# Second layer: banks redistributed, a broadcast in four 32-row products, direct output rows, gated values

### What does this kernel compute?

```python
q = (x @ Wq.T).reshape(B, n_seg, H, SEG, DK)      # H 16, SEG 64, DK 64; a head's rows are 4 tokens x 16 chunks
k = (x @ Wk.T).reshape(B, n_seg, H, SEG, DK)
v = (x @ Wv.T).reshape(B, n_seg, H, SEG, DV)
gate = jax.nn.sigmoid(betas)                      # betas (1, H, 1, DV)
def step(carry, seg):
    mem, z = carry
    q, k, v = seg
    sq = jax.nn.elu(q) + 1.0
    sk = jax.nn.elu(k) + 1.0
    z = z + sk.sum(axis=-2, keepdims=True)
    scores = jnp.einsum('bhsd,bhtd->bhst', q, k) * scale
    att_dot = jnp.einsum('bhst,bhtv->bhsv', jax.nn.softmax(scores, axis=-1), v)
    att_mem = jnp.einsum('bhsd,bhdv->bhsv', sq, mem) / jnp.einsum('bhsd,bhdv->bhsv', sq, z)
    mem = mem + jnp.einsum('bhsd,bhsv->bhdv', sk, v)
    att = gate * att_mem + (1.0 - gate) * att_dot
    y = att.reshape(B, SEG, H * DV) @ Wout.T
    return ((mem, z), y)
...
x = x + s * g                                     # s the attention, g silu of the feed-forward
```

### What was edited?

Eight things are changed together.

- `spread_gate` is four products of 32 rows by 64 columns over 256 moving columns each, into banks 6 and 7, in place of one of 128 by 128 over 512 into bank 1. `gate_diag`, `diag_gz` and the identity behind them have half the columns.
- `out_rows_of` has the attention as the stationary operand, so that output rows come out directly; `keep_y` and `turn_back` are gone.
- The values are multiplied by one less the gate as VectorE copies them out of PSUM; `gated` on GpSimd and its tile are gone, and the gate's place holds exp(beta), capped.
- The keys are turned into bank 3 and the attention into bank 0; the fills use banks 1, 0 and 1.
- ScalarE copies keys in the order of queries (`placed` for `placed_keys`), and the tokens of a segment are taken 0, 3 and 2, 1.
- `place_att` comes after the copy of the turned probabilities, not first.
- `vd` has another layout: a store is four DMAs with rows of 64 numbers, in place of one with rows of 512.
- The waits follow the banks; VectorE scales the output rows first in its segment.

```diff
-                    beta ... broadcast to gate_e [P, 520], exp(-beta), + 1, reciprocal, one_less_gate [P, GH, DK]
+                    beta rows to gate_e [P, DK + GH], exp(beta), min ODDS_TOP; one_less_gate [P, DK] = 1 / (1 + gate_e)
...
-        LATER_BANKS = (3, 0, 1)
+        LATER_BANKS = (1, 0, 1)
+        K_TURNED, ATT_TURNED = 3, 0
...
 store_v:
-                    sp.dma_start(vd[...], v_stage[:, i % 2, :]).then_inc(v_stored[i % 2], 16)
+                    for u in range(T4):
+                        sp.dma_start(heads[u, :, f % 2 * CH // 2:(f % 2 + 1) * CH // 2],
+                                     v_stage[u:P:T4, i % 2, :].rearrange("r (c w) -> r c w", w=DK)).then_inc(v_stored[i % 2], 16)
 turn_k:
+                    pe.wait_ge(a.sdiff_done, m + 1)
                     if m:
                         pe.wait_ge(a.sk_done, m)
-                        pe.wait_ge(a.kept_act, ...)
-                    turn(k_t, m, 0, a.k_turned)
+                    turn(k_t, m, K_TURNED, a.k_turned)
 spread_gate:
                     pe.wait_ge(a.diag_done, rows_so_far(m))
-                    pe.wait_ge(a.kept_dve, min(FILLS + m + 1, FILLS * BATCH))
-                    pe.matmul(bank[1], half_ones[:], diag_gz[:].rearrange("p g v -> p (g v)"),
-                              start=True, stop=True).then_inc(a.gb_done, 1)
+                    if rows_so_far(m) > 1:
+                        pe.wait_ge(a.att_mem_done, rows_so_far(m) - 1)
+                    if m >= 3:
+                        pe.wait_ge(a.y_scaled, (m + 1) // 2 - 1)
+                    for q in range(4):
+                        rows_q = slice(q * 32, (q + 1) * 32)
+                        mm = pe.matmul(bank[6 + q % 2][HALVES[q // 2], 0:256], half_ones[rows_q, HALVES[q // 2]],
+                                       diag_gz[rows_q], start=True, stop=True)
+                    mm.then_inc(a.gb_done, 1)
 memory_rows:
-                    pe.wait_ge(a.att_t_done, 4 * m)
-                    if m >= 3:
-                        pe.wait_ge(a.y_scaled, (m + 1) // 2 - 1)
 turn_att:
-                    pe.wait_ge(a.att_done, m + 1)
+                    pe.wait_ge(a.dot_done, m + 1)
+                    pe.wait_ge(a.kept_act, kept_by_act((m + 1) // NSEG + 1, A_SEGMENT * ((m + 1) % NSEG) + 1)
+                               if m + 1 < SEGMENTS - NSEG else 16 * BATCH)
 out_rows_of:
-                        mm = pe.matmul(bank[7][:, 0:P], wo_t[:, c, :],
-                                       att_t[:, i % 2, c].rearrange("p g (m w) -> p m g w", w=2 * T4),
+                        mm = pe.matmul(bank[7][:, 0:P], att_t[:, i % 2, c].rearrange("p m g u -> p (m g u)"), wo_t[:, c, :],
                                        start=(c == 0), stop=(c == CH // 2 - 1))
...
 TensorE's order in a segment:
                     turn_probs(m)
-                    if m >= 4 and m % 2 == 0:
-                        turn_back(m // 2 - 2)
                     if filling:
+                        if m:
+                            pe.wait_ge(a.kept_dve, FILLS + m)
                         fill(b + 1, A_SEGMENT * n)
...
                     if filling:
+                        if m >= 2:
+                            pe.wait_ge(a.att_t_done, 4 * (m - 1))
                         fill(b + 1, A_SEGMENT * n + 1)
...
                     if filling:
-                        pe.wait_ge(a.kept_dve, FILLS + m)
+                        pe.wait_ge(a.kept_act, kept_by_act(b + 1, A_SEGMENT * n))
                         fill(b + 1, A_SEGMENT * n + 2)
 keep_fill:
-                    to = placed_keys(k_t[:, b % 2], f) if what == K else placed(q_t[:, b % 2], f)
+                    to = placed((q_t, k_t)[what][:, b % 2], f)
 ScalarE's order in a segment:
-                    if m >= 2:
-                        place_att(m - 2)
-                    if m >= 4 and m % 2 == 0:
-                        keep_y(m // 2 - 2)
...
                     act.activation(prob1_t[:].rearrange("p j c -> p (j c)"), bank[2], ACT.Copy).then_inc(a.prob_t_done, 1)
+                    if m >= 2:
+                        place_att(m - 2)
                     if filling:
                         keep_fill(b + 1, A_SEGMENT * n)
 GpSimd:
-                def gated(m):
-                    ...
-                    g.tensor_tensor(att[:, m % 2], att_dot[:], one_less_gate[:], ALU.mult)
 keep_v:
-                    v.tensor_copy(v_stage[:, i % 2, :], fill_bank(b, A_SEGMENT * f + 2)).then_inc(a.kept_dve, 1)
+                    v.tensor_tensor(v_stage[:, i % 2, :].rearrange("p (c w) -> p c w", w=DK),
+                                    fill_bank(b, A_SEGMENT * f + 2).rearrange("p (c w) -> p c w", w=DK),
+                                    one_less_gate[:].unsqueeze(1).to_broadcast([P, CH // 2, DK]), ALU.mult).then_inc(a.kept_dve, 1)
 VectorE's order in a segment:
+                    if m >= 4 and m % 2 == 0:
+                        scale_rows(m // 2 - 2)
                     if has_memory(m - 1):
                         scaled_memory(m - 1)
...
                     if m >= 4 and m % 2 == 0:
-                        scale_rows(m // 2 - 2)
                         finish_rows(m // 2 - 2)
```

More of the change, by code:

```diff
@@ L54 @@
 TIE_DOWN = 1.0 - 2.0 ** -24
+ODDS_TOP = 2.0 ** 86
 def program(nc, t):
@@ L73, in program @@
         half_ones = sb("half_ones", [P, P])
-        ident2 = sb("ident2", [P, DK])
+        ident4 = sb("ident4", [P, DK // 2])
         wq_t = sb("wq_t", [P, CH * DK])
@@ L79, in program @@
         gate_col = sb("gate_col", [P, GH])
-        gate_diag = sb("gate_diag", [P, GH, DK])
-        one_less_gate = sb("one_less_gate", [P, GH, DK])
+        gate_diag = sb("gate_diag", [P, GH, DK // 2])
+        one_less_gate = sb("one_less_gate", [P, DK])
         x1_all = sb("x1_all", [P, TILES, DIM])
@@ L174, in program @@
         b1_r = rows[0:EXPERTS * FB, 5856:5984]
-        gate_e = rows[:, 5984:6504]
+        gate_e = rows[:, 5984:5984 + DK + GH]
         w_p = rows[:, 6504:7624]
-        beta_bc = rows[:, 7624:8144]
+        beta_bc = rows[:, 7624:7624 + DK + GH]
         wo_v = wo_r.rearrange("p (c h v) -> p c h v", h=2, v=DK)
@@ L276, in _ @@
                 sp.dma_start(wd_r, t.L1_ffn_w_down).then_inc(load.blocked, 16)
+                beta_rows = t.L1_attn_betas.rearrange("a h b v -> h (a b v)").unsqueeze(1).to_broadcast([HEADS1, T4, DK])
+                for s_ in range(2):
+                    sp.dma_start(beta_bc[s_ * DK:(s_ + 1) * DK, 0:DK], beta_rows).then_inc(load.betas, 16)
                 beta = t.L1_attn_betas.rearrange("a (j k) b v -> k j (a b v)", k=4)
                 for s_ in range(2):
-                    lanes = slice(s_ * DK, (s_ + 1) * DK)
                     for g in range(2):
-                        sp.dma_start(beta_bc[lanes, 0:512].rearrange("p (j g v) -> p g j v", g=2, v=DK)[:, g],
-                                     beta[2 * g + s_].unsqueeze(0).to_broadcast([DK, PAIRS, DK])).then_inc(load.betas, 16)
                         with nc.allow_non_contiguous_dma(reason="1024 numbers, once"):
-                            sp.dma_start(beta_bc[lanes, 512:520].rearrange("p (j g) -> p g j", g=2)[:, g],
-                                         beta[2 * g + (s_ + g) % 2].rearrange("j v -> v j"),
+                            sp.dma_start(beta_bc[s_ * DK:(s_ + 1) * DK, DK:DK + GH].rearrange("p (j g) -> p g j", g=2)[:, g],
+                                         beta[2 * ((s_ + g) % 2) + g].rearrange("j v -> v j"),
                                          allow_slow_non_contiguous=True).then_inc(load.betas, 16)
@@ L327, in _ @@
                 then(g.memset(half_ones[:], 0.0))
-                then(g.memset(ident2[:], 0.0))
                 for s_ in range(2):
@@ L331, in _ @@
                     then(g.memset(half_ones[lanes, lanes], 1.0))
-                    then(g.affine_select(out=ident2[lanes, :], in_=ident2[lanes, :], compare_op=ALU.not_equal, fill=1.0,
-                                         base=0, pattern=[[-1, DK]], channel_multiplier=1))
+                then(g.memset(ident4[:], 0.0))
+                for q in range(4):
+                    lanes = slice(q * 32, (q + 1) * 32)
+                    then(g.affine_select(out=ident4[lanes, :], in_=ident4[lanes, :], compare_op=ALU.not_equal, fill=1.0,
+                                         base=0, pattern=[[-1, 32]], channel_multiplier=1))
                 g.wait_ge(load.slots_zeroed, 16)
@@ L482, in _ @@
                     act.activation(dst, bank[PLAIN_BANKS[n % len(PLAIN_BANKS)]][:, 0:P], ACT.Copy).then_inc(mo.plain_kept, 1)
-                act.wait_ge(load.betas, 128)
-                act.activation(gate_e, beta_bc, ACT.Exp, scale=-1.0).then_inc(mo.gate_exp, 1)
+                act.wait_ge(load.betas, 96)
+                act.activation(gate_e, beta_bc, ACT.Exp).then_inc(mo.gate_exp, 1)
                 for c, (e, cols, _) in enumerate(chunks):
@@ L654, in _ @@
                         v.wait_ge(mo.gate_exp, 1)
```

(56 more changed lines are left out.)

40 lines of the change are left out of this document (9 added, 31 removed).

### Where does the old version spend its time?

How to read it: one execution, slowest core, us unless ns; L and a number is a source line. 1 busy time by engine, 2 the same in 40 slices (tenths; PEclk the granted TensorE clock), 3 DMA queues, 4 the chain that set the end, 5 groups by cost and what they waited for, 6 DMA issues and landing times. The chain is left out here.

```text
span 1427.8 us, 35069 instructions
## 1 busy us (share of the span) xinstructions
PE 1159.6 (81%) x14065; PEld 707.1 (50%) x14065; DVE 902.2 (63%) x2181; ACT 842.5 (59%) x1369; POOL 332.1 (23%) x300
## 2 busy tenths in 40 slices
PE   6539888377797988978866689999999999989876
PEld 5326677122232333323334356666666666666565
DVE  6770141332677866878746458787868787868764
ACT  1204333187777777777741257676767676767653
POOL 3007100102112011110110013333333333333343
PEclk9999999598899899999985799999999999999998
DMA  9201201000000000000000032222222222222210
GB/s 279 74 0 43 75 28 37 1 0 15 8 8 14 0 14 9 5 14 0 15 15 0 22 97 66 65 65 62 64 62 64 58 65 65 65 65 65 56 30 7
DMA packets 120064, 60.64 MB, mean 42 GB/s; under 512 B 77577, under 2 KB 108659, under 8 KB 119921
## 3 DMA queue, kind: packets, MB, share of 16 engines
q1 hardware_dynamic: 117872, 54.92, 13.8%
q0 software_dynamic: 2048, 3.71, 0.9%
HBM read 33.53 MB, written 25.56 MB: 41 GB/s over the span
## 5 line engine op out<-in xcount | busy, mean ns | idle before, releaser
L964 ACT ACTIVATE probs<-ps 128x1024 f32<-128x1024 f32 x256 | 252.9, 1030 | 23.6 <-PE ps L804 23.0
L818 PE MATMUL ps<-probs,v_aug 128*32 128x512 f32 x1024 | 147.8, 651 | 1.4 <-ACT probs L964 1.1
L804 PE MATMUL ps<-qk_t 32*128 32x512 f16 x512 | 97.4, 404 | 44.1 <-ACT probs L964 41.1
L1573 POOL TENSOR_TENSOR att<-att,att_mem 128x512 f32<-128x512 f32 x56 | 71.4, 1275 | 245.3 <-DVE att_mem L1637 245.3
L1567 POOL TENSOR_TENSOR att<-att_dot,one_less_gate 128x512 f32<-128x512 f32 x64 | 84.0, 1312 | 129.0 <-DVE att_dot L1619 129.0
L804 PEld LDWEIGHTS ps<-qk_t 32*128 32x128 f16 x512 | 23.2, 91 | 182.7 <-ACT probs L964 110.3
L497 ACT ACTIVATE x<-ps,b_t 128x512 f32<-128x512 f32 (+2 forms) x88 | 50.3, 585 | 99.2 <-PE ps L443 98.0
L1514 ACT ACTIVATE prob<-prob 128x512 f32<-128x512 f32 x64 | 40.4, 631 | 115.8 <-DVE prob L1608 115.8
L1503 ACT ACTIVATE att_t<-ps 64x256 f32<-64x256 f32 x256 | 96.5, 377 | 13.5 <-PE ps L1422 8.8
L1494 ACT ACTIVATE k_t<-ps 128x512 f32<-128x512 f32 x64 | 67.0, 1046 | 31.2 <-PE ps L1335 30.8
L831 PE MATMUL ps<-wgu_t,xq_t 128*128 128x352 f32 x128 | 55.1, 560 | 23.1 <-DVE ffn_h L1059 21.1
(11 more groups left out here) (276 smaller groups left out, 2528.1 us busy)
## 6 DMA issues: line engine op xcount, KB each, us to landing
vd<-v_stage SPq DMA_DIRECT2D x64, 256.0 KB, 2.0
v_rows<-vd SPq DMA_DIRECT2D x256, 64.0 KB, 2.5
xs<-zeros SPq DMA_DIRECT2D x1, 2240.0 KB, 11.0
rows<-xs SPq DMA_DIRECT2D x7, 320.0 KB, 6.3
ys<-rows SPq DMA_DIRECT2D x7, 320.0 KB, 2.5
x<-in_L_attn_x SPq DMA_DIRECT2D x8, 256.0 KB, 4.3
x_b<-in_L_attn_x SPq DMA_DIRECT2D x8, 256.0 KB, 2.8
out<-x_all SPq DMA_DIRECT2D x32, 64.0 KB, 1.7
```

The source lines that it names most:

```text
L804: mm = pe.matmul(bank[2 * (m % 2) + k], qk_t[rows_j, g, 1, kb * P:(kb + 1) * P], qk_t[rows_j, g, 0, :], start=True, stop=True)
L818: mm = pe.matmul(bank[4][32 * j:32 * j + 32, :], v_aug[:, kb, g * HG + j, :], probs0[:, (m - 1 + j // 2) % 4, j % 2 * TOK:(j % 2 + 1) * TO ...
L964: act.activation(probs0[:, m % 4, :], ps[:, 2 * (m % 2):2 * (m % 2) + 2, :].rearrange("p a n -> p (a n)"), ACT.Exp, scale=SCALE0).then_inc ...
L1573: g.tensor_tensor(att[:, m % 2], att[:, m % 2], att_mem[:], ALU.add).then_inc(a.att_done, 1)
```

### How long did it take before?

| what | us |
|---|---|
| median of three runs | 1433.48 |
| the profiled execution, its own time | 1429.5 |
| its span in the profile | 1427.8 |
| TensorE busy in the span | 1159.6 (81%) |
| VectorE busy | 902.2 (63%) |
| ScalarE busy | 842.5 (59%) |
| GpSimd busy | 332.1 (23%) |
| chain that ended last, TensorE's part | 31% of the span |

### What was expected?

TensorE, busy 93.9 of 100 us, was taken to bound the 56 filled segments: (0.41 - 0.2 + 0.2) x 56 = 23 us, plus about 4 in the last eight; 1433 - 27 = 1406, stated as 1408 us, range 1388 to 1430.

### What happened to the run time?

New time over old: 0.975, so faster.

The changed kernel takes 1395.21 us (median of 4, 1391.78 to 1397.3) against 1431.39 us before (median of 4): ratio 0.975, 95% interval 0.9728 to 0.9772, so 36 us or 2.5% faster. The profiled execution took 1391.78 us, with a span of 1390.1 us.

What follows compares the result with a forecast made beforehand.

Steps and rivals of the forecast that it cites:

- TensorE's saving: In the 56 filled segments, the broadcast drops from 0.86 to 0.5 us; with the turn back, 0.41 us a segment saved.
- The strongest way to slower: Broadcast's four 32-row products run one after another, 1.72 us instead of 0.86; about 1475 us; chance of slower 0.10.
- The removed turn back: On TensorE, turning the output tile back goes away, saving 0.11 us every second segment.
- both counted terms: Filled segments: query fill and broadcast waits cost 0.2 us; shorter key copy and earlier positive part gain 0.2 us.
- the expected wait of the broadcast for the scaled output rows: TensorE's broadcast waits for VectorE's scaling; part of the 0.2 us a segment charged for new waits.
- the mis-sized term: Last eight segments, without fills, are bound by hand-overs; shorter ones should give about 4 us.
- GpSimd's gating was off the path: GpSimd's gating multiply was taken to be off the path; its removal added nothing to the sum.

### Why was the prediction right, and where its steps missed?

The forecast was 1408 us, faster, and the kernel took 1395: right in direction and inside the stated 1388 to 1430. Its sum was 27 us, and 36 were measured.

**The main cause.** The kernel got faster because TensorE, which bounds the 56 segments that also fill the next batch, has less to do and waits less. In those segments 22.5 us were gained. Of these, 15.1 are less busy time of TensorE: the broadcast in 32-row products is about 10 of them (with it alone back as one 128-row product 10.3 us of busy time returned), the turn back about 3 (0.11 us in the chain, 28 times), and some 1.7 go with the granted clock. The other 7.4 us are less idle time: TensorE's waits for the keys' positive part fell from 11.4 to 2.7 us, and its waits for bank 1, 10.3 us, are gone, against about 9 us of new ones. The last stretch, without fills, gave another 13.0 us, about half of it because ScalarE's placements left its chain. With only the broadcast put back the kernel took 1411.0 us and not 1395.2, with only the placements first again 1413.0. That the bank waits went with the moved banks is read from the waits; no run put the banks back.

**TensorE's saving: right in kind, too large in size.** The forecast took 0.36 us off the broadcast, from how far products on separate quarters of the array overlap in the scores. In the chain it went from 0.86 to 0.66 us, 0.20 saved. Eight instructions of 256 columns at 0.215 us are 1.72 us one by one, so the overlap is 2.6 times, near the scores' 2.8; the 0.5 us written down was more than that overlap gives (1.72 / 2.8 is 0.61). The forecast also charged the broadcast to all 56 segments; it runs 48 times in them, because the first segment of a batch has no memory. So this term was 20 us in the sum and about 10 in the kernel. The strongest way to slower, the products one after another at 1.72 us, did not occur. The removed turn back was 0.11 us every second segment in the chain, or 0.05 a segment, as counted.

**The waits: both counted terms were near, and one was left out.** The forecast let new waits (0.2 us a segment) and removed ones (0.2) cancel. The removed wait is that for the keys' positive part: 8.7 us less, 0.16 a segment. The new ones are 3.6 us ahead of the query fill, 2.4 more ahead of the scores and one of 2.7 for values on their way through DRAM, together 8.7 us, again 0.16 (gaps too short for the list of waits grew by some 4 us besides); the expected wait of the broadcast for the scaled output rows did not occur. What the sum put at nothing is the wait of the broadcast for VectorE to empty bank 1, 10.3 us in 19 times before the change and none after. That this gain made up for the broadcast's missing one, so that the filled segments gave 22.5 us against 23 forecast, is luck.

**The last stretch: the mis-sized term.** Four us were forecast for the segments without fills, 13.0 were gained. By the longer pieces of the chain about 3.5 of them go with the granted clock, which no step of the forecast had. About half is ScalarE's order: there nothing covers it, and in the kernel before the four placements stand in the chain ahead of the keys' positive part. The chain of waits of the kernel before (`att_t` is written by the placements, `sk` is the positive part, the last line the new memory):

```profile
1371.32 0.36 ACT att_t L1503
...
1372.51 0.38 ACT att_t L1503
...
1372.92 0.61 ACT sk L1530
...
1373.55 0.64 ACT sk L1532
...
1374.21 0.70 DVE sk L1693
...
1374.95 0.74 PE ps L1400 x32
```

At full clock a pair of these segments takes 16.0 us before (output rows start at 1378.12 and 1394.13) and 14.2 after (1359.55 and 1373.70); the four placements are 1.6 of the 1.8 us. The stretch has four such pairs, which makes 7 of the 13.0 us. With the placements first again 8.9 us returned in this stretch, some 4 of them with a lower clock. The forecast had seen that the positive part comes 1.5 us earlier, but credited it only where TensorE's own work hides most of it.

**"GpSimd's gating was off the path": true of the kernel before, not of the changed one.** Left out of the kernel before alone, it gained nothing (ratio 1.0034), although VectorE's query step fell from 1.38 to 0.68 us: VectorE then only waited longer for TensorE's broadcast, which itself waits for the value copy ahead of that step. In the changed kernel VectorE's scaling of the output rows stands ahead of the broadcast, and a multiply on GpSimd whose product nobody reads made the query step 1.38 us again and cost 15 us (1410.44 against 1395.21): TensorE waited 7.7 us for the scaled rows and 7.5 for the scaled memory. So the gating's removal brought nothing by itself and was needed to keep what the other parts brought. The forecast's argument asked whether anyone waits for GpSimd, and left out that GpSimd makes VectorE slow.

The Trainium skill, "SBUF — State Buffer", section "SBUF: two separate sides", says that VectorE and GpSimd share a pair of ports under an exclusive lock, which a VectorE instruction with two SBUF inputs needs too against a GpSimd one that reads SBUF. The traces agree: the query step, whose both inputs lie in SBUF, ended 0.55 us after GpSimd's multiply ended and took 1.38 us, while the copy from PSUM under the same multiply kept its 0.68 us. As 0.55 us is less than the 0.68 that the step takes alone, the trace does not show that the step stood still for all of the overlap.

**The parts do not add up.** Undone singly, the broadcast, the placements, the gating and the transposed output tile cost 16, 18, 16 and 23 us, 73 in sum and twice the gain. The runs show two reasons. Undoing a part in the changed kernel brings waits that the kernel before never had: with the transposed tile back TensorE's broadcast waits 12.3 us for the scaled rows, and with GpSimd's multiply back it is the two waits above. And shortening one engine's work can leave another in charge, as when the gating alone was left out of the kernel before. The share of each part in the 36 us is not known from these runs; only the gating was tried from the other side.

No run tried the broadcast with all four products in one bank. The Trainium skill, "TensorEngine Tiling (Array Packing)", section "Restrictions and Gotchas", says that different row tiles can't access the same PSUM bank at once. In the changed kernel two of the four row groups share each of banks 6 and 7, in different halves of the partitions, and the eight instructions still overlapped 2.6 times (1.72 us one by one, 0.66 in the chain); whether one bank would be slower no run here shows.

### What carries over to other kernels?

Where several engines are close to the limit, ask of each part of a change not only what it takes off the bound, but whether it keeps a neighbour from becoming the next one; here a part that was worth nothing alone was worth 15 us beside the others. Undo a part with the new waits in place, and you price it in the new kernel only. List the waits of the engine that bounds the stretch over the whole of it, before and after: here that shows a wait of 10.3 us for a bank, which the forecast had not counted. Look for the same instruction at two durations in one kernel: if the longer one overlaps GpSimd and reads twice from SBUF, try to move the GpSimd work into an instruction that already runs; here that was a copy out of PSUM, which took 0.68 us with and without the multiply. Price the stretches without filler work apart, because there an order that TensorE otherwise hides is paid in full, and look at the granted clock before you compare them.

### What did the runs show of the hardware?

- A 128x512 GpSimd multiply of 1.27 us doubled a VectorE instruction with two SBUF inputs from 0.68 to 1.38 us, whether its product was used or not; a VectorE copy from PSUM under the same multiply stayed at 0.68 us, and a reduction from PSUM under another GpSimd multiply at 0.69 us.
- Eight instructions of 256 columns on four 32-row groups and two column halves added 0.66 us to the chain, where four of 256 columns over the whole array added 0.86. Two row groups wrote each of the two banks.
- With the granted clock at a share of 0.74 to 0.84, sixteen 128x128 products added 3.41 us to the chain; at 1.00 they added 1.79.
- ScalarE's copy of 128x512 out of PSUM took 1.05 us into one order of the target and 0.60 us into the other, with the same source.
- With the values stored in rows of 64 numbers the kernel moved 145256 packets under 512 B, against 77577; each of the four stores of 64 KB landed after 2.0 us in the median, as the one store of 256 KB had.
